# 1024-token attention: the value product takes four key tiles in every fourth step, and all long products come in two pieces in the steps between

## Chip, cores and metric

The kernel runs on one core of one Trainium2 chip. The metric is the device time of one execution in microseconds (us), from the core's first instruction to its last; lower is better.

## What is computed

The input is an image of 128 channels and 224 x 224 pixels. After a group norm it passes two transformer blocks and is added to the input. The first block attends inside 1024 windows of 7 x 7 tokens, the second inside 49 windows of 32 x 32 = 1024 tokens. The change concerns the second only. For each window (4 heads of 32 channels):

```python
qkv = (x @ qkv_w.T).reshape(B, N, 3, NUM_HEAD, hd).transpose(2, 0, 3, 1, 4)
attn = jnp.einsum('bhnd,bhmd->bhnm', q, k) * hd ** 0.5
attn = jax.nn.softmax(attn + bias[None], axis=-1)
out = jnp.einsum('bhnm,bhmd->bhnd', attn, v).transpose(0, 2, 1, 3).reshape(B, N, D)
net = out @ proj_w.T + proj_b + x
net = layernorm(net, ln_g, ln_b)
net = (net @ fc1_w.T + fc1_b) @ fc2_w.T + fc2_b + net
```

All of it is float32; q and k are split into a high and a low float16 part for the scores. The two products of the MLP have no nonlinearity between them, so the kernel has folded them into one 128 x 128 matrix.

## The kernel before

`build` runs four stages one after the other: setup, the 7 x 7 windows (`block_stage`), the 1024-token windows (`grid_stage`), and a last stage that turns the result and adds the input. The change is in `grid_stage`.

**Steps.** A window is worked off in 32 steps (`UNITS`), one for each of 8 query tiles and 4 heads. Every engine runs the same two loops, over the windows w and the steps s, unrolled in Python. The engines have no common clock: each works its own queue in order and waits on semaphores. In step s, the engines do this:

- TensorE (PE) turns the probabilities of unit s-3 with eight 128 x 128 transposes, four into each half of `t_ps` (L1038; the first four wait for ScalarE's copy of the unit before, the second four for VectorE's). Then it makes the scores of unit s (L1058, two products of 512 columns into one of two buffers of `s_ps`). Then it does one piece of a long product, if one is due, and the value product (L1081), if one is due.
- VectorE (DVE) copies the second half of `t_ps` to `g_probs_t` (L1192), then adds bias to the scores and takes the row's minimum (L1203), and after these it reads the result of a long product whose last piece stood in step s-1 (`turns_at(w, s - 1)`).
- ScalarE (ACT) copies the first half of `t_ps` (L1132), then takes the exponential of unit s-1 (L1141), and after that reads the result of a long product whose last piece stood in step s.

**The value product.** 256 queries (a group of 8 steps) are multiplied with 8 key tiles. The four heads go to four groups of 32 columns of the PE array at once. `KT_RUN = 2` key tiles are taken in each odd step: 8 products in the source, 16 instructions in the trace, since float32 takes two passes. `LAG = 11` says how many steps after a group's first unit its value product begins.

**Long products.** `GRID_TURNS` lists them with their half of the window and the window's offset: k and q (of w+1, taken from `m_ps` by ScalarE), v (of w+1, ScalarE), mn (the mean, ScalarE), var (the variance, ScalarE), pj (the projection, read as `g_z` by VectorE, L1172), y (the MLP, read as `g_y` by VectorE, L1180). `TURN_STEPS` gives the steps in which the pieces of each stand. All share one bank of PSUM, `m_ps`. So the first piece of each waits until the one before it in the list has been read (`tenant_before`; the semaphores `taken`, shown below as `g_took_...`). mn and var use 32-column groups too and stand behind the value product in their step.

**Other work.** VectorE also turns the tokens of window w+2 (`WIN_STEPS`, L1156) and multiplies a finished half of the output with the inverse row sums (`g_att`, kind "r", in steps `O_DONE`, 26 and 10 before). GpSimd (POOL) splits k and q, squares z, and makes `fin` from y. SyncE (SP) issues all DMAs of the stage in one queue: `restack` (16 DMAs each for k and q), the mean and the reciprocal deviation through DRAM and back to all partitions (`mean`, `spread_rstd`), the inverse row sums likewise (`inverse`), loads and stores.

Of the kernel before, what the change touches and what calls it, by code (L numbers as in the profile page):

```python
# [32 lines left out]
P = 128  # L33
# [24 lines left out]
NWIN = GN_ * GN_  # L58
QT = GT // P
UNITS = QT * NH  # L60
# [29 lines left out]
def spread(ap, dim, n):  # L90
# [8 lines left out]
KINDS = ("w", "mn", "var", "y", "k", "q", "r", "pj", "cz", "v", "o", "t")  # L99


GRID_TURNS = [("y", 0, -1, 0), ("k", 0, 1, 0), ("mn", 0, 0, 0), ("k", 1, 1, 0), ("pj", 1, -1, 0),
              ("q", 0, 1, 0), ("var", 1, -1, 0), ("y", 1, -1, 0), ("q", 1, 1, 0), ("v", 0, 1, 0),
              ("pj", 0, 0, 0), ("v", 1, 1, 0), ("var", 0, 0, 0)]

TURN_STEPS = [(0, 2), (4, 6), (7,), (8, 10), (12,), (14, 16), (17,), (18, 20), (22, 24), (26,), (28,), (30,), (31,)]
WIN_STEPS = [23, 31]
TILED = ("mn", "var")
KT_RUN = 2
BLOCK_TURNS = [("v", 0, UPS, 0), ("o", 0, -3, 1), ("cz", 0, -4, 2), ("t", 0, -2, 0), ("t", 1, -2, 3),  # L110
               ("k", 0, UPS, 1), ("var", 0, -4, 2), ("pj", 0, -3, 0), ("q", 0, UPS, 3), ("y", 0, -4, 2)]
GRID_PER = {kind: 1 if kind == "mn" else 2 for kind in KINDS}
# [682 lines left out]
def grid_stage(nc, own, net1, net2, inverses, token_rows, c):  # L795
# [93 lines left out]
        n %= UNITS  # L889
        return (v, n // GROUP, n % GROUP) if there(v, NWIN) else None  # L890

    O_DONE = [LAG + UNITS // 2 - 1, LAG - 1]
    INV_STEP = [UNITS // 2 + 2, 2]
    INV_BLOCKS = P // SQUARE

# [4 lines left out]
    with nc.Block() as block:  # L900
        @block.sync
        def _(sp):
            def load(w):

                if positive(w):
                    sp.wait_ge(win_made, 2 * w)
                for g in range(P // SQUARE):
                    first = ((w // GN_) * GW * HW + (w % GN_) * GW) * P + g * SQUARE
                    src = bass.AP(net1.tensor, first, [[P, GW], [HW * P, GW], [1, SQUARE]])
                    sp.dma_start(tokens[g * SQUARE:(g + 1) * SQUARE, :].rearrange("i (t j) -> i t j", j=SQUARE), src  # L910
                                 ).then_inc(tokens_in, 16)

            def store(w, half):
                sp.wait_ge(fin_done, count(w, half))
                dst = net2[:, bass.ds(w * GT + half * HALF, HALF)]
                sp.dma_start(dst, fin[:, half, :]).then_inc(stored[half], 16)

            def inverse(v, half):

                n = count(v, half)  # L920
                sp.wait_ge(inv_turned, n)
                for b in range(INV_BLOCKS):
                    dst = bass.AP(inverses.tensor, half * (UNITS // 2) * P + b * SQUARE, [[P, UNITS // 2], [1, SQUARE]])
                    sp.dma_start(dst, inv_t[b * SQUARE:b * SQUARE + UNITS // 2, half, :]).then_inc(inv_out, 16)
                sp.wait_ge(inv_out, 16 * INV_BLOCKS * n)
                if positive(n - 1):
                    sp.wait_ge(taken["r"], n - 1)
                for h in range(NH):
                    src = bass.AP(inverses.tensor, half * (UNITS // 2) * P + h * P, [[0, HD], [NH * P, QT // 2], [1, P]])
                    sp.dma_start(inv_all[HD * h:HD * (h + 1), :].rearrange("p (t q) -> p t q", q=P), src  # L930
                                 ).then_inc(inv_in, 16)

            def mean(w):

                sp.wait_ge(taken["mn"], w + 1)
                if positive(w):
                    sp.wait_ge(mean_in, 16 * w)
                sp.dma_start(token_rows[0, :].rearrange("(a t) -> a t", a=TILE_COLS),
                             mean_s[0:P:SQUARE, :]).then_inc(mean_out, 16)
                sp.wait_ge(mean_out, 16 * (w + 1))  # L940
                if positive(w):
                    sp.wait_ge(taken["pj"], 2 * w)
                sp.dma_start(res[:, :], bass.AP(token_rows.tensor, 0, [[0, P], [1, GT]])).then_inc(mean_in, 16)

            def spread_rstd(v, half):

                n = count(v, half)
                sp.wait_ge(rstd_made, n)
                if positive(n - 1):
                    sp.wait_ge(rstd_in, 16 * (n - 1))  # L950
                sp.dma_start(token_rows[1, 0:HALF].rearrange("(a t) -> a t", a=TILE_COLS),
                             rstd_s[0:P:SQUARE, :]).then_inc(rstd_out, 16)
                sp.wait_ge(rstd_out, 16 * n)
                if positive(n - 1):
                    sp.wait_ge(taken["y"], n - 1)
                sp.dma_start(rstd[:, :], bass.AP(token_rows.tensor, GT, [[0, P], [1, HALF]])).then_inc(rstd_in, 16)

            def body(w, wh, p):
                if there(w - 1, NWIN):
                    spread_rstd(w - 1, 0)  # L960
                    inverse(w - 1, 1)
                if there(w + 2, NWIN):
                    load(w + 2)
                if there(w - 1, NWIN):
                    store(w - 1, 0)
                if there(w + 1, NWIN):


                    sp.wait_ge(split_done, split_count("k", 1, w + 1))
                    restack(sp, kstack[1 - p], kh, kl, slice(0, GT), K_COPIES, k_stacked)  # L970
                if there(w, NWIN):
                    mean(w)
                if there(w - 1, NWIN):
                    spread_rstd(w - 1, 1)
                if there(w, NWIN):
                    inverse(w, 0)
                if there(w - 1, NWIN):
                    store(w - 1, 1)
                if there(w + 1, NWIN):
                    sp.wait_ge(split_done, split_count("q", 1, w + 1))  # L980
                    restack(sp, qstack[1 - p], qh, ql, slice(0, GT), Q_COPIES, q_stacked)

            load(0)
            over(sp, body)
            for half in range(2):
                sp.wait_ge(stored[half], 16 * NWIN)

        @block.tensor
        def _(t):
            def product(w, p, turn_at, kind, half, v, piece, pieces):  # L990
# [8 lines left out]
                if kind in ("k", "q"):  # L999
                    if kind == "k" and half == 0 and piece == 0:  # L1000
                        t.wait_ge(win_made, count(v, 1))
                    at = 0 if kind == "q" else P
                    mm = t.matmul(m_ps[:, to], qkv_t[:, at:at + P], win[1 - p][:, cols], start=True, stop=True)  # L1003
                elif kind == "v":
                    for n in range(QT // 2):
                        at = half * HALF + n * P
                        mm = t.matmul(m_ps[:, n * P:(n + 1) * P], win[1 - p][:, at:at + P],
                                      qkv_t[:, 2 * P:3 * P], start=True, stop=True)
                elif kind == "pj":
                    t.wait_ge(taken["r"], count(v, half))  # L1010
                    mm = t.matmul(m_ps[:, :], proj_t[:, :], att[:, :], start=True, stop=True)
                elif kind == "mn":
                    t.wait_ge(win_made, count(v, 1))
                    n = GT // TILE_COLS
                    for a in range(TILE_COLS):
                        mm = t.matmul(m_ps[SQUARE * a:SQUARE * (a + 1), 0:n], c["mean_w"][:, 0:SQUARE],
                                      win[p][:, a * n:(a + 1) * n], start=True, stop=True)
                elif kind == "var":
                    t.wait_ge(sq_made, count(v, half))
                    n = HALF // TILE_COLS  # L1020
                    for a in range(TILE_COLS):
                        mm = t.matmul(m_ps[SQUARE * a:SQUARE * (a + 1), 0:n], c["mean_w"][:, 0:SQUARE],
                                      sq[:, a * n:(a + 1) * n], start=True, stop=True)
                else:
                    mm = t.matmul(m_ps[:, to], mlp_t[:, :], z[:, to], start=True, stop=True)
# [208 lines left out]
        def _(g):  # L1234
# [26 lines left out]
                g.tensor_tensor(sq[:, :], z[:, :], z[:, :], ALU.mult).then_inc(sq_made, 1)  # L1261

            def body(w, wh, p):
                if there(w - 1, NWIN):
                    finish(w - 1, 0)
                if there(w + 1, NWIN):
                    split("k", 0, w + 1)
                    split("k", 1, w + 1)
# [1 line left out]
                    square(w - 1, 1)  # L1270
                if there(w + 1, NWIN):
                    split("q", 0, w + 1)
                if there(w, NWIN):

                    g.wait_ge(win_made, count(w, 1))
                    g.wait_ge(mean_in, 16 * (w + 1))
                    g.tensor_tensor(res[:, :], win[p][:, :], res[:, :], ALU.subtract).then_inc(res_made, 1)
                if there(w - 1, NWIN):
                    finish(w - 1, 1)
                if there(w + 1, NWIN):  # L1280
                    split("q", 1, w + 1)
                if there(w, NWIN):
                    square(w, 0)

            g.memset(row_inv[:, :, :], 0.0).then_inc(cleared, 1)
            over(g, body)
# [145 lines left out]
```

## Time and profile before

| | us |
|---|---|
| median of 3 runs | 4862.13 |
| lowest and highest | 4861.43, 4867.13 |
| the profiled execution | 4862.49 |
| its span, first to last instruction | 4860.2 |
| of it, first to last score product of the 1024-token windows | 1179.7 to 4629.4 |

The trace comes from the profiled execution. An engine's busy time is that in which at least one of its instructions runs. Matmuls overlap one another, and the trace gives each a modelled end, so the start of one and the start of the next tell more than the durations.

### The profile page before, as it was taken

Reading aid. Unit: us, or ns where it says so; the run is one execution under the profiler, and the core shown is the slowest. Engines: PE = TensorE matmul, PEld = TensorE weight load, DVE = VectorE, ACT = ScalarE, POOL = GpSimd, SP = SyncE. Lnnn points to the kernel's source line nnn. Section 1 sums busy time; section 2 is a strip of 40 time slices with the busy share of each in tenths; the row PEclk is TensorE's granted clock in tenths of the full one; section 3 lists DMA queues with packets and bytes.
Section 4 is the critical chain, followed back from the end, with each engine's and each line's share of the span. In section 5 each row is a group of like instructions: output and inputs, shape, how many; then the busy total and the mean of one; then the engine's idle time right before and its main releaser. Section 6 shows DMA issues by size and latency. Waiting matters only on the chain. (4 is left out here: it accounts for less than half of the span.)

```text
span 4860.2 us, 121617 instructions
## 1 busy us (share of the span) xinstructions
PE 4539.0 (93%) x46974; PEld 3162.7 (65%) x46974; DVE 4064.8 (84%) x6656; ACT 3787.3 (78%) x6727; POOL 1296.5 (27%) x968
## 2 busy tenths in 40 slices
PE   2899999996999999999999999999999999999943
PEld 1577777774666666666666666666666666666623
DVE  5688888884888888888888888888888888888823
ACT  0577777774888888888888888888888888888844
POOL 0455555552122122212212221121222122122100
PEclk7899999997999999999999999999999999999976
DMA  7566666662222222222222222222222222222168
GB/s 234 138 160 160 160 162 162 161 156 69 67 69 71 65 69 72 68 67 71 69 67 70 70 69 64 70 70 68 71 69 69 65 68 72 70 67 69 54 283 363
DMA packets 501725, 499.97 MB, mean 103 GB/s; under 512 B 283613, under 2 KB 402473, under 8 KB 498473
## 3 DMA queue, kind: packets, MB, share of 16 engines
q1 hardware_dynamic: 483752, 438.19, 33.8%
q10 hardware_dynamic: 16400, 28.38, 1.6%
q0 software_dynamic: 1008, 25.69, 1.3%
q8 instruction: 376, 6.16, 0.5%
q14 instruction: 189, 1.54, 0.1%
HBM read 208.21 MB, written 78.27 MB: 59 GB/s over the span
## 5 line engine op out<-in xcount | busy, mean ns | idle before, releaser
L1203 DVE CUSTOM_DVE_ANT_0 g_probs<-g_s_ps,gbias 128x1024 f32<-128x1024 f32 x1568 | 1905.0, 1215 | 28.8 <-PE g_s_ps L1058 26.4
L1141 ACT ACTIVATE g_probs<-g_probs,row_min 128x1024 f32<-128x1024 f32 x1568 | 1796.7, 1146 | 18.5 <-DVE row_min L1203 17.4
L1038 PEld LDWEIGHTS g_t_ps<-ident,g_probs 128*128 128x128 f32 x12544 | 1401.9, 141 | 419.3 <-issue 249.3
L1038 PE MATMUL g_t_ps<-ident,g_probs 128*128 128x128 f32 x12544 | 1672.3, 276 | 0.4 <-ACT g_probs L1141 0.2
L1192 DVE COPY g_probs_t<-g_t_ps 128x512 f32<-128x512 f32 x1568 | 1077.0, 687 | 370.0 <-PE g_t_ps L1038 368.8
L1132 ACT ACTIVATE g_probs_t<-g_t_ps 128x512 f32<-128x512 f32 x1568 | 933.6, 595 | 490.2 <-PE g_t_ps L1038 487.3
L1058 PE MATMUL g_s_ps<-g_kstack,g_qstack 128*128 128x512 f16 x3136 | 934.3, 380 | 15.3 <-DMA g_qstack<-g_ql 14.7
L1081 PE MATMUL g_o_ps<-g_probs_t,g_vals 128*32 128x256 f32 x12544 | 838.8, 385 | 23.3 <-DVE g_att L1165 22.9
L1081 PEld LDWEIGHTS g_o_ps<-g_probs_t,g_vals 128*32 128x32 f32 x12544 | 335.7, 109 | 487.4 <-issue 248.5
L1254 POOL TENSOR_SCALAR fin<-g_y,out_b_g 128x512 f32<-128x512 f32 x98 | 153.5, 1566 | 830.5 <-issue 812.9
L1058 PEld LDWEIGHTS g_s_ps<-g_kstack,g_qstack 128*128 128x128 f16 x3136 | 306.9, 98 | 34.8 <-DMA g_qstack<-g_ql 15.0
L1261 POOL TENSOR_TENSOR g_sq<-g_z 128x512 f32<-128x512 f32 x98 | 102.0, 1041 | 791.3 <-DVE g_z L1172 791.3
L789 POOL TENSOR_SCALAR done_strip<-y,out_b_b 128x392 f32<-128x392 f32 x128 | 209.2, 1634 | 354.6 <-DVE y L745 268.6
L1141 ACT ACTIVATION_READ_ACCUMULATOR g_probs<-g_probs,row_min 128x1 f32 x1568 | 300.6, 192 | 0.0
L1003 PE MATMUL g_m_ps<-win,qkv_t_g 128*128 128x256 f32 x784 | 241.9, 392 | 16.0 <-DVE win L1156 12.3
L641 ACT ACTIVATE vals<-m_ps 64x512 f32<-64x512 f32 x128 | 75.7, 592 | 201.7 <-PE m_ps L562 201.7
L772 POOL TENSOR_TENSOR shifted<-score,row_max 128x784 f32<-128x784 f32 x128 | 195.4, 1526 | 94.9 <-DVE row_max L712 94.9
L1244 POOL CAST g_kh<-g_kq 128x512 f16<-128x512 f32 x98 | 59.9, 611 | 571.6 <-ACT g_kq L1100 571.6
L1003 PEld LDWEIGHTS g_m_ps<-win,qkv_t_g 128*128 128x128 f32 x784 | 144.2, 192 | 94.3 <-DVE g_y L1180 25.2
L1374 PE MATMUL l_t_ps<-ident,mixed 128*128 128x128 f32 x392 | 71.8, 344 | 125.0 <-ACT mixed L1353 74.2
L1244 POOL CAST g_qh<-g_kq 128x512 f16<-128x512 f32 x98 | 59.9, 611 | 451.7 <-ACT g_kq L1100 451.7
L1353 ACT ACTIVATE mixed<-rows 128x896 f32<-128x896 f32 x56 | 95.8, 1843 | 101.8 <-PE l_t_ps L1374 51.4
(149 smaller groups left out, 5631.9 us busy)
## 6 DMA issues: line engine op xcount, KB each, us to landing
stack<-parts SPq DMA_DIRECT2D x1024, 98.0 KB, 2.3
chunk<-in_x SPq DMA_DIRECT2D x49, 512.0 KB, 8.2
strip<-in_x SPq DMA_DIRECT2D x32, 784.0 KB, 8.2
net<-done_strip SPq DMA_DIRECT2D x32, 784.0 KB, 4.4
tokens<-net SPq DMA_DIRECT2D x196, 128.0 KB, 2.7
g_kstack<-g_kh SPq DMA_DIRECT2D x392, 64.0 KB, 2.0
g_kstack<-g_kl SPq DMA_DIRECT2D x392, 64.0 KB, 2.0
g_qstack<-g_qh SPq DMA_DIRECT2D x392, 64.0 KB, 2.0
```

Of the source, the lines that this page charges most:

```text
L772: g.tensor_tensor(shifted[:, :, :], score[:, b, :, :], spread(row_max[:, b, :], 2, BT), ALU.subtract).then_inc(shift_done, 1)
L789: g.tensor_scalar(dst, y[:, b, :].rearrange("p (w r c) -> p w r c", r=BW, c=BW), c["out_b"]["b"][:, 0:1], None, ALU.add).then_inc(unit_don ...
L1003: mm = t.matmul(m_ps[:, to], qkv_t[:, at:at + P], win[1 - p][:, cols], start=True, stop=True)
L1038: mm = t.transpose(t_ps[:, k, m * P:(m + 1) * P], probs[:, u % BUFS, at:at + P], c["ident"][:, :])
L1058: mm = t.matmul(s_ps[:, b, k * 512:(k + 1) * 512], qstack[p][:, h, qt * P:(qt + 1) * P], kstack[p][:, h, k * 512:(k + 1) * 512], start=Tru ...
L1081: mm = t.matmul(o_ps[HD * h:HD * (h + 1), col:col + QG * P], vals[pv][:, kt, HD * h:HD * (h + 1)], probs_t[g % 2][:, h, kt, :], start=(kt ...
L1132: a.activation(probs_t[g % 2][:, h, 0:4, qi * P:(qi + 1) * P], t_ps[:, 0, :], ACT.Copy).then_inc(pt_copied[0], 1)
L1141: a.activation(of, of, ACT.Exp, bias=row_min[:, u % BUFS:u % BUFS + 1], scale=-1.0, accum_out=row_sum[:, v % 2, u:u + 1]).then_inc(exp_don ...
L1192: v_.tensor_copy(probs_t[g % 2][:, h, 4:8, qi * P:(qi + 1) * P], t_ps[:, 1, :].rearrange("p (k q) -> p k q", k=4)).then_inc(pt_copied[1], 1)
L1203: v_.tensor_tensor_reduce(probs[:, s % BUFS, :], s_ps[:, b, :], c["gbias"][:, h, at:at + GW, :].rearrange("p r c -> p (r c)"), 1.0, 3.0e38 ...
L1244: g.tensor_copy(hi[:, cols], kq[:, :]).then_inc(high_made, 1)
L1254: g.tensor_scalar(fin[:, half, :], y[:, :], c["out_b"]["g"][:, 0:1], None, ALU.add).then_inc(fin_done, 1)
```

## The change

1. `KT_RUN` goes from 2 to 4. The value product takes four key tiles (32 instructions in the trace) in steps 3, 7, 11, ..., 31, and none in the other odd steps. `O_DONE` becomes steps 23 and 7, those in which the last key tiles of a half are multiplied.
2. The long products get a new order and new steps, none of them in a step with a value product but for mn and var. v and pj come in two pieces, as k, q and y did before. y of the first half is now made in its own window, in steps 29 and 30, and no longer in steps 0 and 2 of the next.
3. `WIN_STEPS` goes from 23 and 31 to 28 and 30. The queues of SyncE and GpSimd are put into the order that goes with it.

```diff
-GRID_TURNS = [("y", 0, -1, 0), ("k", 0, 1, 0), ("mn", 0, 0, 0), ("k", 1, 1, 0), ("pj", 1, -1, 0),
-              ("q", 0, 1, 0), ("var", 1, -1, 0), ("y", 1, -1, 0), ("q", 1, 1, 0), ("v", 0, 1, 0),
-              ("pj", 0, 0, 0), ("v", 1, 1, 0), ("var", 0, 0, 0)]
-
-TURN_STEPS = [(0, 2), (4, 6), (7,), (8, 10), (12,), (14, 16), (17,), (18, 20), (22, 24), (26,), (28,), (30,), (31,)]
-WIN_STEPS = [23, 31]
+GRID_TURNS = [("k", 0, 1, 0), ("k", 1, 1, 0), ("mn", 0, 0, 0), ("pj", 1, -1, 0), ("q", 0, 1, 0),
+              ("q", 1, 1, 0), ("var", 1, -1, 0), ("v", 0, 1, 0), ("y", 1, -1, 0), ("v", 1, 1, 0),
+              ("pj", 0, 0, 0), ("var", 0, 0, 0), ("y", 0, 0, 0)]
+
+TURN_STEPS = [(0, 1), (2, 4), (7,), (8, 9), (10, 12), (13, 14), (15,), (16, 17), (18, 20), (21, 22), (24, 25), (27,),
+              (29, 30)]
+WIN_STEPS = [28, 30]
 TILED = ("mn", "var")
-KT_RUN = 2
+
+KT_RUN = 4
...
-    O_DONE = [LAG + UNITS // 2 - 1, LAG - 1]
+    O_DONE = [LAG + UNITS // 2 - KT_RUN, LAG - KT_RUN]
...
                 if there(w - 1, NWIN):
-                    spread_rstd(w - 1, 0)
                     inverse(w - 1, 1)
+                    store(w - 1, 0)
                 if there(w + 2, NWIN):
                     load(w + 2)
-                if there(w - 1, NWIN):
-                    store(w - 1, 0)
...
-                if there(w - 1, NWIN):
-                    store(w - 1, 1)
                 if there(w + 1, NWIN):
                     sp.wait_ge(split_done, split_count("q", 1, w + 1))
                     restack(sp, qstack[1 - p], qh, ql, slice(0, GT), Q_COPIES, q_stacked)
+                if there(w - 1, NWIN):
+                    store(w - 1, 1)
+                if there(w, NWIN):
+                    spread_rstd(w, 0)
...
-                    for n in range(QT // 2):
-                        at = half * HALF + n * P
-                        mm = t.matmul(m_ps[:, n * P:(n + 1) * P], win[1 - p][:, at:at + P],
+                    for m in range(piece * n // P, (piece + 1) * n // P):
+                        at = half * HALF + m * P
+                        mm = t.matmul(m_ps[:, m * P:(m + 1) * P], win[1 - p][:, at:at + P],
...
-                    mm = t.matmul(m_ps[:, :], proj_t[:, :], att[:, :], start=True, stop=True)
+                    mm = t.matmul(m_ps[:, to], proj_t[:, :], att[:, to], start=True, stop=True)
...
-                if there(w - 1, NWIN):
-                    finish(w - 1, 0)
...
                     split("q", 0, w + 1)
+                    split("q", 1, w + 1)
...
-                if there(w + 1, NWIN):
-                    split("q", 1, w + 1)
                 if there(w, NWIN):
                     square(w, 0)
+                    finish(w, 0)
```

**On PE, from the projection of the second half (L1011, now L1013) to the product behind it in the list.** Before, from the projection in step 12, with step 13 left out:

```order
L1011 MATMUL g_m_ps<-g_att,proj_t_g 128x512 [waits g_took_r,g_took_k]
...
L1038 MATMUL g_t_ps<-ident,g_probs 128x128 [waits g_pt_copied0,g_exp_done]
L1038 MATMUL g_t_ps<-ident,g_probs 128x128 x3
L1038 MATMUL g_t_ps<-ident,g_probs 128x128 [waits g_pt_copied1]
L1038 MATMUL g_t_ps<-ident,g_probs 128x128 x3
L1058 MATMUL g_s_ps<-g_kstack,g_qstack 128x512 [waits g_biased]
L1058 MATMUL g_s_ps<-g_kstack,g_qstack 128x512
L1003 MATMUL g_m_ps<-win,qkv_t_g 128x256 [waits g_took_pj]
```

After, steps 9 and 10:

```order
L1013 MATMUL g_m_ps<-g_att,proj_t_g 128x256 [waits g_took_r]
L1040 MATMUL g_t_ps<-ident,g_probs 128x128 [waits g_pt_copied0,g_exp_done]
L1040 MATMUL g_t_ps<-ident,g_probs 128x128 x3
L1040 MATMUL g_t_ps<-ident,g_probs 128x128 [waits g_pt_copied1]
L1040 MATMUL g_t_ps<-ident,g_probs 128x128 x3
L1060 MATMUL g_s_ps<-g_kstack,g_qstack 128x512 [waits g_biased]
L1060 MATMUL g_s_ps<-g_kstack,g_qstack 128x512
L1005 MATMUL g_m_ps<-win,qkv_t_g 128x256 [waits g_took_pj]
```

The product q, which waits for the projection to be read, stood two steps behind it and now stands in the very next step.

**On DVE, where that projection is read (L1174, `g_z`), after the change, steps 9 to 11.**

```order
L1194 COPY g_probs_t<-g_t_ps 128x4x128 [waits g_turned]
L1205 ISA g_probs,row_min<-g_s_ps,gbias 128x1024 [waits g_scored,g_turned]
L1205 ISA row_min 128x1
L1194 COPY g_probs_t<-g_t_ps 128x4x128 [waits g_turned]
L1205 ISA g_probs,row_min<-g_s_ps,gbias 128x1024 [waits g_scored,g_turned]
L1205 ISA row_min 128x1
L1174 SCALAR_TENSOR_TENSOR g_z<-g_m_ps,proj_b_g,g_res 128x512 [waits g_pe_y,g_pe_pj,g_res_made]
L1194 COPY g_probs_t<-g_t_ps 128x4x128 [waits g_group_done,g_turned]
```

The read of the projection stands behind the biased scores of step 10, which wait for the scores that PE makes in step 10.

## Rows read from the trace of the kernel before

**Rows 1.** Stretches: from:to, length; PE, PEld, DVE, ACT, POOL busy; clock, DMA share, GB/s.

```profile
1230.00:4500.00 3270.00, 3247.55 (x29818) 2249.45 (x29816) 2914.30 (x5001) 2768.45 (x4957) 678.45 (x600) 1.00 0.27 69
4500.00:4860.00 360.00, 214.05 (x1711) 151.21 (x1710) 181.78 (x268) 210.25 (x261) 30.44 (x28) 0.81 0.58 235
```

**Rows 2.** The same for the score products alone (L1058): PE and PEld.

```profile
1981.00:2051.60 70.60, 19.04 (x64) 6.26 (x64) 1.00 0.27 70
```

**Rows 3.** Timeline of PE, 2001 to 2006: start, us, engine, line, what.

```profile
2001.31 0.59 PE L1058 MATMUL g_s_ps<-g_kstack,g_qstack 128*128 128x512 f16 x2
2001.83 1.07 PE L1081 MATMUL g_o_ps<-g_probs_t,g_vals 128*32 128x256 f32 x16
2002.83 1.09 PE L1038 MATMUL g_t_ps<-ident,g_probs 128*128 128x128 f32 x8
2003.76 0.59 PE L1058 MATMUL g_s_ps<-g_kstack,g_qstack 128*128 128x512 f16 x2
2004.19 0.59 PE L1003 MATMUL g_m_ps<-win,qkv_t_g 128*128 128x256 f32 x2
2004.63 1.04 PE L1038 MATMUL g_t_ps<-ident,g_probs 128*128 128x128 f32 x8
2005.50 0.59 PE L1058 MATMUL g_s_ps<-g_kstack,g_qstack 128*128 128x512 f16 x2
```

**Rows 4.** Waits, 1400 to 4400 us: us in total, times, longest.

```profile
ACT g_probs_t L1132 <- PE g_t_ps L1038: 425.1, 723, 1.2
...
PE g_o_ps L1081 <- DVE g_att L1165: 19.6, 43, 0.8
```

**Rows 5.** Timeline, step 4: the first k piece behind the read of y.

```profile
2030.55 0.59 PE L1058 MATMUL g_s_ps<-g_kstack,g_qstack 128*128 128x512 f16 x2
...
2031.16 0.30 PEld L1003 LDWEIGHTS g_m_ps<-win,qkv_t_g 128*128 128x128 f32 x2 [0.52 <-DVE g_y L1180]
...
2031.70 1.04 PE L1038 MATMUL g_t_ps<-ident,g_probs 128*128 128x128 f32 x8
```

**Rows 6.** Timeline, steps 29 and 30: scores, biased scores, z, then v.

```profile
2014.83 0.59 PE L1058 MATMUL g_s_ps<-g_kstack,g_qstack 128*128 128x512 f16 x2
...
2015.64 1.22 DVE L1203 CUSTOM_DVE_ANT_0 g_probs<-g_s_ps,gbias 128x1024 f32<-128x1024 f32 x1
...
2016.78 0.75 DVE L1172 SCALAR_TENSOR_TENSOR g_z<-g_m_ps,proj_b_g,g_res 128x512 f32<-128x512 f32 x1
...
2017.72 1.05 PE L1007 MATMUL g_m_ps<-qkv_t_g,win 128*128 128x128 f32 x8
```

**Rows 7.** Timeline, step 21: scores, then the read of y.

```profile
1997.11 0.59 PE L1058 MATMUL g_s_ps<-g_kstack,g_qstack 128*128 128x512 f16 x2
...
1999.07 0.69 DVE L1180 TENSOR_TENSOR g_y<-g_m_ps,g_rstd 128x512 f32<-128x512 f32 x1
```

**Rows 8.** Timeline of ACT and DVE, 1999 to 2004.

```profile
1999.83 1.14 ACT L1141 ACTIVATE g_probs<-g_probs,row_min 128x1024 f32<-128x1024 f32 x1
...
2000.38 1.22 DVE L1203 CUSTOM_DVE_ANT_0 g_probs<-g_s_ps,gbias 128x1024 f32<-128x1024 f32 x1
...
2001.63 1.15 ACT L1141 ACTIVATE g_probs<-g_probs,row_min 128x1024 f32<-128x1024 f32 x1
...
2002.12 1.22 DVE L1203 CUSTOM_DVE_ANT_0 g_probs<-g_s_ps,gbias 128x1024 f32<-128x1024 f32 x1
...
2003.26 0.71 DVE L1156 STREAM_TRANSPOSE win<-tokens 128x512 f32<-128x512 f32 x1
2003.53 0.60 ACT L1132 ACTIVATE g_probs_t<-g_t_ps 128x512 f32<-128x512 f32 x1 [0.65 <-PE g_t_ps L1038]
...
2003.96 0.69 DVE L1192 COPY g_probs_t<-g_t_ps 128x512 f32<-128x512 f32 x1
```

**Rows 9.** Timeline: reciprocal deviation made, sent back to all partitions; below, that DMA's KB, landing.

```profile
2021.77 0.31 ACT L1120 ACTIVATE g_rstd_s<-g_lnv 128x128 f32<-128x128 f32 x1
...
2023.71 0.34 SPq L956 DMA_DIRECT2D g_rstd<-token_rows  x1
...
g_rstd<-token_rows SPq DMA_DIRECT2D x98, 256.0 KB, 3.1
```

## The prediction, as it stood before the changed kernel had run

> **What bounds the kernel now.** I read the stretches of the profile first. Between 1230 and 4500 us only the 1024-token windows run. PE is busy 3247.55 of 3270 us there, DVE 2914.30 (89%), ACT 2768.45 (85%), and PE's clock is at its upper level of 2.4 GHz (granted 1.00) throughout [rows 1]. A window takes 70.60 us: such a stretch holds exactly the 64 score products of 32 steps [rows 2]. Next come the waits: those that add up on ACT (425.1 us) and DVE end with PE's transposes, and PE's own are small [rows 4]. So PE sets the pace, and what counts is each start on PE against the next. DVE and ACT are not far behind it, though: their margin is 10 to 15%, and that is an average over steps.
>
> PE's timeline gives the price of each part of a step [rows 3]. Transposes in an undisturbed step: 2004.63 to 2005.50, 0.87 us. Scores: 2003.76 to 2004.19, 0.43. One piece of a long product (two passes): 2004.19 to 2004.63, 0.44. A step without a piece is 1.30, one with a piece 1.74. A value block of two key tiles, with what stands before and behind it, runs from 2001.31 to 2003.76, 2.45 in all.
>
> **Term 1, fewer value blocks: -2.2 us per window.** The four sets of passes of a value block (two key tiles, two passes, four heads side by side) need 4 x 0.22 = 0.87 us at the pitch of the k piece, so scores, block and transposes would take 0.43 + 0.87 + 0.87 = 2.17. They take 2.45. The 0.28 are paid around the block: scores 0.52 in place of 0.43, transposes 0.93 in place of 0.87, and about 0.12 inside it [rows 3]. 16 blocks become 8, with the same passes: -8 x 0.28 = -2.2. That this goes with the block and not with its length is an assumption; if it went with length, the term would be 0. mn and var stand behind a value block before and after, so nothing changes for them. v and pj have the same columns in two pieces as in one.
>
> **Term 2, two waits that go: -0.8.** The first k piece waited for the read of y: scores to transposes 1.15 us (2030.55 to 2031.70) and not 0.87 for scores and piece, so 0.28 [rows 5]. k now starts in step 0, and the y ahead of it is read in step 31, while the long value block runs. And the value product of step 11 waited for `g_att`, read in step 10: 19.6 us in 43 windows, 0.46 each [rows 4]. That read is now in step 7. Together -0.74, say -0.8 with the restart.
>
> **Term 3, two waits that come: +4.8.** All long products share the bank `m_ps`. DVE reads a projection or a y only in the step behind its last piece, and there behind the biased scores, which need PE's scores of that same step. Before, the next product stood two steps behind. Now q starts in step 10 behind a projection that ended in step 9, and v in step 21 behind a y that ended in step 20. PE executes in order, so transposes and scores of the next steps queue behind the waiting product; with them wait ACT and DVE. The trace has the whole chain. In step 29, scores at 2014.83, biased scores from 2015.64, z from 2016.78 to 2017.53, and the v product that waits for it starts at 2017.72. Right behind the scores it would have started at 2014.83 + 0.43 = 2015.26. The distance is 2.46 us [rows 6]. For y: scores at 1997.11, so the product could start at 1997.54; y is read by 1999.07 + 0.69 = 1999.76, 2.22 later, and up to 0.19 more until PE runs again (2017.72 less 2017.53): 2.2 to 2.4 [rows 6, 7]. I take 2.4 twice. Bounds: 2.2 and 2.5 each. Nothing on DVE can be earlier, since both reads stand behind scores that PE makes last.
>
> The Trainium skill (Perfetto Trace Analysis, Matmuls) speaks against such an order: independent groups should rotate through PSUM banks, so that the evacuation of one overlaps the next one's products. With a bank of its own for q and v, term 3 would be 0 and the sum -0.2 per window; the rows show one bank, and the sum goes by them.
>
> **Term 4, the pace between value steps: +2.8.** Work on PE is now bunched: a value step takes 0.87 + 0.43 + 8 x 0.22 + 0.28 = 3.3 us, the three others 1.30 or 1.74. ACT needs 1.80 per step (1999.83 to 2001.63), DVE 1.74 (2000.38 to 2002.12) [rows 8]. During the value step both catch up; they cannot work ahead, since their next copy needs the next transposes. In the three others PE may lead them by about 0.4: ACT's copy ends at 2004.13 and DVE's at 2004.65, and PE needs them at 2004.63 and, for the second four transposes, at 2004.63 + 0.44 = 5.07 [rows 3, 8]. So each group of three costs what ACT or DVE needs, less PE's own time, less 0.4. A read by ACT is as long as its copy, about 0.56; one by DVE is 0.6 to 0.7 [rows 8].
> - Steps 4 to 6: two have no piece. PE 1.74 + 2 x 1.30 = 4.34; ACT 3 x 1.80 + 0.56 (k) = 5.96. Cost 1.2.
> - Steps 28 to 30: PE 4.78; DVE 3 x 1.74 + 0.7 (win) = 5.92. Cost 0.7.
> - Steps 24 to 26: PE 4.78, ACT 5.40. Cost 0.2.
> - Steps 0 to 2, 12 to 14 and 16 to 18: PE 5.22, ACT 5.96. Cost 0.3 each, 0.9 in all; reads in the step ahead of a value step are free.
> - Steps 8 to 10 and 20 to 22: nothing beyond the waits of term 3, in which both engines catch up.
>
> Sum 3.0; I take 2.8, as the reads of term 3 free a little. Bounds: with a lead 0.2 larger in six groups it is 1.6, with one 0.2 smaller 4.0.
>
> **Moved at no cost.** The projection now waits for `g_att` in steps 8 and 24; DVE can read `o_ps` at the end of the value step, and PE has 1.30 us of transposes and scores before it asks: 0.69 for the read fits, with 0.3 to spare [rows 3]. SP's and POOL's queues: y of the first half is read in step 31 and needs `spread_rstd`, which took from 2022.08 to 2023.71 and 3.1 us more to land, 4.7 us [rows 9]. From var in step 27 to that read are steps 28 to 30 and DVE's part of 31, some 7 us. POOL's work (678 of 3270 us [rows 1]) has gaps everywhere. If that cover went, see the fourth rival.
>
> **The sum.** Per window -2.2 - 0.8 + 4.8 + 2.8 = +4.6 us. Both waits of term 3 exist in the 47 windows that have a neighbour on both sides: 47 x 4.6 = 216. The first and last window add about 2. On the profiled execution (4862.49, against a median of 4862.13) that gives 5080 us, +4.5%. With terms 3 and 4 at their lower ends it is +3.0 per window, 5005; at the upper ends +6.0, 5145. Both at one end at once is unlikely; I take 5020 to 5130.
>
> **Rivals.**
> - *PE has hidden slack; not slower.* PE's busy time is no proof of a limit, as matmul ends are modelled. If DVE were the bound (89% busy [rows 1]) and PE ran ahead of it, the new waits would be paid from the lead, and terms 1 and 2 would remain at most: -3.0 x 47, 4720 us. It decides at a lead of 2.4 us. The rows speak against it: PE may be 0.4 us ahead, and ACT and DVE wait for it, not it for them. Chance 3%. The Trainium skill states the general form of this doubt (Perfetto Trace Analysis, Identifying the Most-Contended Engine): matmul busy share is a poor measure for TensorE.
> - *The waits pay for the pace.* Terms 3 and 4 would overlap, and only one counts: term 4 is nothing, +1.8 x 47, 4947 us. For it: PE's loss in one step gives ACT and DVE time. Against it: the costly groups, steps 4 to 6 and 28 to 30, are not those with the waits. 6%.
> - *The clock falls.* Where PE was busy 214.05 of 360 us the granted clock was 0.81 on average [rows 1]. If each wait cost one step's PE time (1.74 us) again at 1.2 GHz, that is +3.5 x 47 more, 5245 us. Between 1230 and 4500 us it held 1.00 with waits of at most 0.8 us [rows 1, 4]; no row shows it with 2.4. 6%.
> - *The deviation comes late.* If `spread_rstd` met the 16 restack DMAs of q in SP's queue, y in step 31 would wait: at 1 us per window, 5127 us. 4%, beside a 2% remainder for mishaps in either direction.
> - That the change doesn't do what it says is excluded by the order of instructions, which shows the blocks of 16 products and the new neighbours.
>
> **How the numbers follow.** The forecast, 5080 us within 5020 to 5130, has 79%; the rivals 3, 6, 6 and 4%, and 2% remain. The same range is the one stated: what it leaves out, with the forecast's own tails, is about 2 in 10. A measurement of this kernel tells 0.2%, some 10 us, from no change. Faster by more: 3%. Within it: 2%. Slower: 95%.
>
> **What will show it.** Window length near 75.2 us in place of 70.60. PE waiting for `g_z` in step 10 and for `g_y` in step 21 for some 2.3 us each, near 100 us each over the stage. PE's share in the stage near 93%. Starts from scores through a value block of 32 to the next scores near 3.3 us apart; 3.5 or more would undo term 1. Waits of PE's transposes for ACT's and DVE's copies, in steps 6, 7 and 30 above all, which the trace before does not have. The prediction is wrong if the waits on `g_z` and `g_y` are under 1.5 us, or if a window is under 73 us.

## The result, and the profile after the change

| | median, us | against before, 95% interval |
|---|---|---|
| before (same chip) | 4862.51 | |
| changed | 5070.47 | 1.0427 (1.0412 to 1.0442) |

The change makes the kernel 208 us slower. The forecast was 5080, within 5020 to 5130. The profiled execution took 5069.53 us, its span was 5067.9.

First the same view as [rows 1], then that of [rows 2] for two neighbouring windows, score products alone:

```profile
1230.00:4700.00 3470.00, 3233.80 (x29951) 2326.46 (x29950) 2891.66 (x4993) 2720.36 (x4944) 675.18 (x600) 0.99 0.25 65
...
2445.79:2520.19 74.40, 19.04 (x64) 6.26 (x64) 1.00 0.26 65
2520.19:2596.26 76.07, 19.50 (x64) 6.37 (x64) 0.98 0.25 64
```

PE is busy 93% of the stage, where it was 99%. DVE is at 83%, ACT at 78%: no engine fills the time that PE gave up. And there are two kinds of window. Most take 74.40 us with the clock at its upper level. 19 of the 48 intervals between window starts are near 76.07, and in these the granted clock is below 1.00. Before, every window of the stage but the first was within 0.4 us of 70.60, at 1.00.

The waits between 1400 and 4500 us, as in [rows 4]:

```profile
ACT g_probs_t L1134 <- PE g_t_ps L1040: 500.6, 331, 3.3
DVE g_probs_t L1194 <- PE g_t_ps L1040: 474.4, 378, 3.0
...
PE g_m_ps L1005 <- DVE g_z L1174: 91.2, 42, 2.5
PE g_m_ps L1009 <- DVE g_y L1182: 86.4, 41, 2.4
```

PE waits 2.2 us for `g_z` and 2.1 us for `g_y`, once in every window. ACT and DVE then wait for PE: their single waits reach 3 us, where the longest was 1.2. The wait on `g_att` in step 11 is gone, and so is PE's on y ahead of the first k piece. The timeline of step 10 shows the chain that [rows 6] foretold:

```profile
1566.12 0.59 PE L1060 MATMUL g_s_ps<-g_kstack,g_qstack 128*128 128x512 f16 x2
...
1566.94 1.21 DVE L1205 CUSTOM_DVE_ANT_0 g_probs<-g_s_ps,gbias 128x1024 f32<-128x1024 f32 x1
...
1568.08 0.75 DVE L1174 SCALAR_TENSOR_TENSOR g_z<-g_m_ps,proj_b_g,g_res 128x512 f32<-128x512 f32 x1
...
1568.88 0.70 PE L1005 MATMUL g_m_ps<-win,qkv_t_g 128*128 128x256 f32 x2 [2.16 <-DVE g_z L1174]
...
1569.42 1.04 PE L1040 MATMUL g_t_ps<-ident,g_probs 128*128 128x128 f32 x8
1570.29 0.59 PE L1060 MATMUL g_s_ps<-g_kstack,g_qstack 128*128 128x512 f16 x2
1570.82 1.93 PE L1083 MATMUL g_o_ps<-g_probs_t,g_vals 128*32 128x256 f32 x32
1572.68 1.09 PE L1040 MATMUL g_t_ps<-ident,g_probs 128*128 128x128 f32 x8
1573.61 0.59 PE L1060 MATMUL g_s_ps<-g_kstack,g_qstack 128*128 128x512 f16 x2
```

Scores to scores, step 10 takes 1570.29 - 1566.12 = 4.17 us in place of 1.74: 2.43 for the wait and the restart behind it. Step 21 takes 4.12, 2.38 more. Step 11, with a block of four key tiles, takes 3.32. A step with two tiles took 2.45 [rows 3]; two of them, less a step without a piece (a bare step) of 1.30, are 3.60, so a merged block saves 0.28.

The pace between value steps is seen in the same execution, on PE and on ACT: steps 5 and 6 are bare and begin at 1555.49 and 1557.29.

```profile
1555.49 0.59 PE L1060 MATMUL g_s_ps<-g_kstack,g_qstack 128*128 128x512 f16 x2
1556.39 1.06 PE L1040 MATMUL g_t_ps<-ident,g_probs 128*128 128x128 f32 x8 [0.30 <-ACT g_probs_t L1134]
1557.29 0.59 PE L1060 MATMUL g_s_ps<-g_kstack,g_qstack 128*128 128x512 f16 x2
...
1558.90 0.59 PE L1060 MATMUL g_s_ps<-g_kstack,g_qstack 128*128 128x512 f16 x2
```

```profile
1555.65 0.59 ACT L1134 ACTIVATE g_probs_t<-g_t_ps 128x512 f32<-128x512 f32 x1
1556.13 1.15 ACT L1143 ACTIVATE g_probs<-g_probs,row_min 128x1024 f32<-128x1024 f32 x1
...
1557.26 0.59 ACT L1134 ACTIVATE g_probs_t<-g_t_ps 128x512 f32<-128x512 f32 x1
...
1558.87 0.60 ACT L1134 ACTIVATE g_probs_t<-g_t_ps 128x512 f32<-128x512 f32 x1
```

PE's two bare steps take 1.80 and 1.61 us, not 1.30, and it waits for ACT's copy. ACT goes from copy to copy in 1.61 us (1555.65, 1557.26, 1558.87), with no idle time. The prediction had read 1.80 from [rows 8]. The trace before shows the shorter need too, where ACT has a read to catch up with:

```profile
2004.02 1.14 ACT L1141 ACTIVATE g_probs<-g_probs,row_min 128x1024 f32<-128x1024 f32 x1
...
2005.15 0.59 ACT L1100 ACTIVATE g_kq<-g_m_ps 128x512 f32<-128x512 f32 x1
2005.63 0.60 ACT L1132 ACTIVATE g_probs_t<-g_t_ps 128x512 f32<-128x512 f32 x1
2006.11 1.16 ACT L1141 ACTIVATE g_probs<-g_probs,row_min 128x1024 f32<-128x1024 f32 x1
```

The exponential takes 1.13 us from start to start and the copy 0.48: 1.61 in all. The read adds 0.48.

Step 27 has a wait that the prediction did not have. The variance behind the value block needs GpSimd's square of z:

```profile
1607.40 1.93 PE L1083 MATMUL g_o_ps<-g_probs_t,g_vals 128*32 128x256 f32 x32
...
1608.21 1.04 POOL L1263 TENSOR_TENSOR g_sq<-g_z 128x512 f32<-128x512 f32 x1 [11.09 <-DVE g_z L1174]
...
1609.40 0.43 PE L1024 MATMUL g_m_ps<-g_sq,mean_w 128*32 128x128 f32 x8
```

The square ends at about 1609.25, and the product follows at once. Scores to scores, step 27 takes 3.81 us, and step 15, with the other variance and the same block, 3.54: 0.27 lost per window.

What the clock does shows in one slow window, in stretches around step 21 (columns as in [rows 1]), with PE's timeline below:

```profile
1440.00:1445.00 5.00, 2.90 (x22) 2.14 (x20) 4.17 (x7) 3.53 (x6) 0.00 (x0) 1.00 0.29 79
1445.00:1448.00 3.00, 3.00 (x13) 2.75 (x14) 0.10 (x1) 0.95 (x2) 1.57 (x1) 0.51 0.44 106
1448.00:1453.00 5.00, 5.00 (x55) 3.48 (x54) 4.26 (x7) 3.09 (x7) 0.00 (x0) 0.95 0.41 101
```

```profile
1444.97 1.18 PE L1009 MATMUL g_m_ps<-qkv_t_g,win 128*128 128x128 f32 x4 [2.10 <-DVE g_y L1182]
1445.95 1.92 PE L1040 MATMUL g_t_ps<-ident,g_probs 128*128 128x128 f32 x8
1447.65 1.00 PE L1060 MATMUL g_s_ps<-g_kstack,g_qstack 128*128 128x512 f16 x2
1448.49 0.61 PE L1009 MATMUL g_m_ps<-qkv_t_g,win 128*128 128x128 f32 x4
```

The granted clock was 1.00 in the five microseconds with the wait of 2.10 us. Right behind it, it fell to half, 1.2 GHz: the eight transposes took 1.70 us from start to the scores' start, and not 0.87. A moment later it was back. That cost 76.07 - 74.40 = 1.67 us, in 19 windows.

So the loss per window is 74.40 - 70.60 = 3.8 us: +4.8 for the two waits, +1.9 for the pace, +0.3 for step 27, -2.3 for eight blocks fewer, -0.8 for the two old waits. That makes 3.9, read step by step, 0.1 more than the windows differ by. 47 x 3.8 = 179; the first window adds 1, the clock 19 x 1.67 = 32. The sum is 212 us; counted from the first window, the last one starts 211 us later than before.

### The profile page after: what moved, and what is told of

It is laid out like the page before. It is cut to its first block and busy times, and to the rows that moved or that the text cites. A ratio compares the mean times of both kernels' runs of the same rounds, so it can differ in the third digit from the quotient of the medians.

```text
span 5067.9 us, 122009 instructions
## 1 busy us (share of the span) xinstructions
PE 4527.9 (89%) x47170; PEld 3249.0 (64%) x47170; DVE 4048.0 (80%) x6656; ACT 3742.5 (74%) x6727; POOL 1292.3 (25%) x968
## 5 line engine op out<-in xcount | busy, mean ns | idle before, releaser
L1083 PE MATMUL g_o_ps<-g_probs_t,g_vals 128*32 128x256 f32 x12544 | 757.9, 382 | 0.9 <-DVE g_probs_t L1194 0.9
L1083 PEld LDWEIGHTS g_o_ps<-g_probs_t,g_vals 128*32 128x32 f32 x12544 | 367.9, 109 | 368.3 <-issue 146.0
L1009 PE MATMUL g_m_ps<-qkv_t_g,win 128*128 128x128 f32 x784 | 134.0, 298 | 100.4 <-DVE g_y L1182 99.0
L1009 PEld LDWEIGHTS g_m_ps<-qkv_t_g,win 128*128 128x128 f32 x784 | 124.6, 207 | 149.3 <-DVE g_y L1182 122.2
L1374 PE MATMUL l_t_ps<-ident,mixed 128*128 128x128 f32 x392 | 70.7, 340 | 124.8 <-ACT mixed L1353 73.8
L723 DVE TENSOR_TENSOR probs<-expd,row_inv 128x784 f32<-128x784 f32 x128 | 169.9, 1327 | 4.6 <-PE m_ps L594 0.2
```

The source lines that it names most:

```text
L723: v.tensor_tensor(probs[:, 1 - b, :, :, 0:BT].rearrange("p n h m -> p h n m"), expd[:, 1 - b, :, :].rearrange("p (h n) m -> p h n m", h=NH ...
L1009: mm = t.matmul(m_ps[:, m * P:(m + 1) * P], win[1 - p][:, at:at + P], qkv_t[:, 2 * P:3 * P], start=True, stop=True)
L1083: mm = t.matmul(o_ps[HD * h:HD * (h + 1), col:col + QG * P], vals[pv][:, kt, HD * h:HD * (h + 1)], probs_t[g % 2][:, h, kt, :], start=(kt ...
```

## The experiments

The theory was that two waits on reads of the shared bank, with the clock that falls behind them, make the loss, and that the value blocks of four tiles in themselves gain a little and lose it by the pace. Its rival: the bunching costs, whatever the waits. Eight kernels were run, each timed against the kernel before on the same chip.

### Both waits made shorter

```diff
-TURN_STEPS = [(0, 1), (2, 4), (7,), (8, 9), (10, 12), (13, 14), (15,), (16, 17), (18, 20), (21, 22), (24, 25), (27,),
+TURN_STEPS = [(0, 1), (2, 4), (7,), (8,), (10, 12), (13, 14), (15,), (16, 17), (18, 20), (22,), (24, 25), (27,),
```

> The changed kernel with the projection in one piece in step 8 and the second half of v in one piece in step 22: each of the two products now has one more step between it and the read it waits for. Theory (the waits on g_z and g_y and the clock that falls behind them make the loss): the two steps with a wait cost 1.3 us less each, 74.4 - 2.6 = 71.8 us per window, a wait of some 0.9 us is left in steps 10 and 22, the clock stays at its upper level: about 4916 us. Rival (the loss comes from bunching the value product, through ScalarE's and VectorE's pace): ScalarE and VectorE are no faster, so the waits turn into waits for their copies and the time stays within 20 us of 5070.

Measured: 4916.39 us, 1.0117 (1.0100 to 1.0134). One window, columns as in [rows 1]:

```profile
2462.31:2534.09 71.78, 69.57 (x648) 49.19 (x647) 62.48 (x111) 58.91 (x107) 14.65 (x13) 1.00 0.27 68
```

The windows are within 0.4 us of 71.78, but for the first and the last, and the clock stays at 1.00. PE's waits for `g_z` and `g_y` are at most 1.0 us. 154 of the 208 us are gone with two numbers: 126 by the waits (48 x 2.62), the rest by the clock. The rival falls.

### Only one of the two waits

```diff
-... (21, 22), (24, 25) ...
+... (22,), (24, 25) ...
```

> The changed kernel with only the second half of v moved to one piece in step 22; the wait on g_z in step 10 stays as it was. Theory: 1.3 us per window less, 61 us, and if the clock falls behind the wait of step 21 only, another 30 us: about 4980 us with the clock at its upper level throughout. Rival on the clock (it falls behind either wait): it falls as often as before, now behind step 10, and the time is about 5009.

```diff
-... (8, 9), (10, 12) ...
+... (8,), (10, 12) ...
```

> The changed kernel with only the projection of the second half moved to one piece in step 8; the wait on g_y in step 21 stays. Theory: 61 us less, and the clock still falls behind step 21 in about every second or third window: about 5009 us. Rival (one wait of 2.3 us in a window is not enough for the clock to fall, it takes both): about 4980.

Measured: 5040.2 us (1.0371, 1.0354 to 1.0388) with the wait on `g_z` kept, 5040.4 (the same ratio) with that on `g_y`. Both theories on the clock missed. The waits themselves go as expected: an undisturbed window is 73.12 us, 1.3 less than 74.40. But more windows are disturbed than with both waits: 37 and 38 of 48, where it was 19. Two windows of the first kernel, score products alone:

```profile
2433.16:2506.28 73.12, 19.03 (x64) 6.26 (x64) 1.00 0.26 66
2506.28:2581.00 74.72, 19.50 (x64) 6.37 (x64) 0.98 0.25 65
```

Either wait alone can make the clock fall, and the number of falls is not the number of waits. Nor does each wait bring its own falls: in the changed kernel, 18 of the 19 begin in step 21 and one in step 10; with the wait of step 10 alone, all 37 begin there or at the start of step 11. With 61 us expected from the shorter wait, 30 came, since 18 more windows pay 1.6 each.

### Four tiles alone, in the old order

```diff
-KT_RUN = 2
+KT_RUN = 4
...
-    O_DONE = [LAG + UNITS // 2 - 1, LAG - 1]
+    O_DONE = [LAG + UNITS // 2 - KT_RUN, LAG - KT_RUN]
```

> The kernel before with KT_RUN = 4 and the read of the output in steps 23 and 7, and nothing else: the old order and steps of the long products. Theory: terms 1 and 2 give 2.2 + 0.5 us per window, the pace between value steps takes back more, since odd steps between are now without a piece, and short waits of some 0.9 us on reads in steps 14, 22 and 30 come: near 72.1 us per window, 4935 us (4880 to 4980). Rival (value blocks of four tiles cost nothing but save their switches): 4862 - 130 = 4730 us.

Measured: 4947.39 us, 1.0182 (1.0165 to 1.0199), with windows of 72.35 us at full clock. The merged block alone, in the old steps, makes the kernel slower. The old steps of the long products leave steps between value blocks bare, and such a step takes 1.44 us, not 1.30. They also have three waits of 0.7 us (30.4, 29.3 and 27.1 us in some 42 windows); from scores to scores, each of the three steps is 0.9 to 1.0 longer.

### Tokens turned in the value steps

Based on the kernel with both waits short:

```diff
-WIN_STEPS = [28, 30]
+WIN_STEPS = [27, 31]
```

> The kernel both_waits_short with the tokens of window w+2 turned in VectorE's steps 27 and 31, beside the value product, in place of 28 and 30. Theory (term 4: a read on VectorE in the first of three steps between value steps is paid by TensorE beyond its lead of some 0.4 us): step 29 goes from 2.34 us to 1.74, 0.6 us x 48 = 29 us less than 4916: 4887 us. Rival (what is lost in step 29 is no wait for VectorE): 4916, no change.

Measured: 4888.3 us, 1.0055 (1.0040 to 1.0071), 28 us less than 4916.39. PE in step 29, first with [28, 30], then with [27, 31]:

```profile
2527.13 0.59 PE L1060 MATMUL g_s_ps<-g_kstack,g_qstack 128*128 128x512 f16 x2
2527.56 0.59 PE L1027 MATMUL g_m_ps<-g_z,mlp_t_g 128*128 128x256 f32 x2
2527.99 0.60 PE L1040 MATMUL g_t_ps<-ident,g_probs 128*128 128x128 f32 x4
2528.97 0.66 PE L1040 MATMUL g_t_ps<-ident,g_probs 128*128 128x128 f32 x4 [0.38 <-DVE g_probs_t L1194]
2529.47 0.59 PE L1060 MATMUL g_s_ps<-g_kstack,g_qstack 128*128 128x512 f16 x2
```

```profile
2514.42 0.60 PE L1060 MATMUL g_s_ps<-g_kstack,g_qstack 128*128 128x512 f16 x2
2514.85 0.60 PE L1027 MATMUL g_m_ps<-g_z,mlp_t_g 128*128 128x256 f32 x2
2515.28 1.04 PE L1040 MATMUL g_t_ps<-ident,g_probs 128*128 128x128 f32 x8
2516.16 0.59 PE L1060 MATMUL g_s_ps<-g_kstack,g_qstack 128*128 128x512 f16 x2
```

Scores to scores 2.34 us became 1.74. In the first, PE's second four transposes wait for DVE's copy, which stands behind the turned tokens. This is the part of term 4 in steps 28 to 30 on its own: 0.6 us per window for one DVE operation in the wrong step.

### One wait longer

Based on the kernel that keeps the wait on `g_z`, with a new tile `g_spare`:

```diff
                     v_.nop(nofuse=True)
+                    if half == 1:
+                        v_.scalar_tensor_tensor(spare[:, :], m_ps[:, :], c["proj_b"]["g"][:, 0:1],
+                                            res[:, half * HALF:(half + 1) * HALF],
+                                            ALU.add, ALU.add)
                     v_.scalar_tensor_tensor(z[:, :], m_ps[:, :], c["proj_b"]["g"][:, 0:1],
```

> The kernel z_wait_kept with VectorE doing the operation of g_z twice for the second half, the first time into a spare tile, so that the wait of step 10 is 0.7 us longer. Theory: 0.7 x 48 = 34 us more than 5040, and the clock falls in nearly every window instead of three of four, up to 16 more: 5074 to 5090 us. Rival (the clock falls by something else than the length of the wait): 34 us at most, with no more falls than before.

Measured: 5092.73 us, 1.0476 (1.0460 to 1.0492), 52 us more than 5040.2 and 3 above the expected range. The wait is now 2.82 us, and what follows it runs slowly:

```profile
2552.90 0.70 PE L1006 MATMUL g_m_ps<-win,qkv_t_g 128*128 128x256 f32 x2 [2.82 <-DVE g_z L1179]
2553.43 1.32 PE L1041 MATMUL g_t_ps<-ident,g_probs 128*128 128x128 f32 x8
2554.54 1.06 PE L1061 MATMUL g_s_ps<-g_kstack,g_qstack 128*128 128x512 f16 x2
2555.53 1.08 PE L1084 MATMUL g_o_ps<-g_probs_t,g_vals 128*32 128x256 f32 x8
```

Every window of the steady stretch takes 75.1 us or more, against 73.12 + 0.7 = 73.8 if the clock had held; it fell in 47 of 48, where it was 37. So the longer wait brings more falls, and the rival is out. Over all kernels, none fell with waits up to 1.0 us. The length is not all: the changed kernel has a wait of 2.2 us in step 10 too, and the clock fell behind it once.

### A wait put into the kernel before

One number changed, with blocks of two tiles and the old order as they were:

```diff
-TURN_STEPS = [(0, 2), (4, 6), (7,), (8, 10), (12,), (14, 16), (17,), (18, 20), (22, 24), (26,), (28,), (30,), (31,)]
+TURN_STEPS = [(0, 2), (4, 6), (7,), (8, 10), (12,), (13, 16), (17,), (18, 20), (22, 24), (26,), (28,), (30,), (31,)]
```

> The kernel before with one number changed: the first piece of q's first half in step 13, right behind the projection of step 12, in place of 14. Theory: TensorE waits for g_z in step 13, 2.4 us x 47 = 113 us, 4975 us; and where the clock falls behind it, 1.6 us each, up to 5050. Rival (the wait costs only together with value blocks of four tiles, since two-tile blocks leave TensorE slack): within 20 us of 4862.

Measured: 5039.87 us, 1.0367 (1.0351 to 1.0382).

```profile
2536.72 0.59 PE L1058 MATMUL g_s_ps<-g_kstack,g_qstack 128*128 128x512 f16 x2
2539.47 0.70 PE L1003 MATMUL g_m_ps<-win,qkv_t_g 128*128 128x256 f32 x2 [2.15 <-DVE g_z L1172]
2540.10 1.53 PE L1081 MATMUL g_o_ps<-g_probs_t,g_vals 128*32 128x256 f32 x16
2541.56 1.97 PE L1038 MATMUL g_t_ps<-ident,g_probs 128*128 128x128 f32 x8
2543.32 0.93 PE L1058 MATMUL g_s_ps<-g_kstack,g_qstack 128*128 128x512 f16 x2
```

One product that starts one step too early costs 178 us, without any block of four tiles: some 2.5 us x 47 = 117 for the wait, and some 60 for the clock, since 37 of 48 windows are 1.5 us longer than the rest. The wait is enough by itself.

### Four tiles without the waits

Based on the changed kernel, the long products in another order, so that nothing starts right behind a projection or a y (of the first two lists and `WIN_STEPS`, only the new lines are printed):

```diff
+GRID_TURNS = [("k", 0, 1, 0), ("k", 1, 1, 0), ("q", 0, 1, 0), ("mn", 0, 0, 0), ("pj", 1, -1, 0),
+              ("q", 1, 1, 0), ("var", 1, -1, 0), ("v", 0, 1, 0), ("v", 1, 1, 0), ("y", 1, -1, 0),
+              ("pj", 0, 0, 0), ("var", 0, 0, 0), ("y", 0, 0, 0)]
+TURN_STEPS = [(0, 2), (4, 5), (6,), (7,), (8, 9), (12, 14), (15,), (16, 18), (20, 21), (22,), (24, 25), (27,),
+              (28, 30)]
+WIN_STEPS = [27, 31]
...
                     split("k", 1, w + 1)
+                    split("q", 0, w + 1)
                 if there(w - 1, NWIN):
                     square(w - 1, 1)
                 if there(w + 1, NWIN):
-                    split("q", 0, w + 1)
                     split("q", 1, w + 1)
```

> The value product in four tiles as in the changed kernel, but the long products in an order and in steps in which no product starts in the step behind a projection or y of the same three: q of the first half moves to step 6, the projection of the second half stands in 8 and 9 with nothing in 10, y of the second half in step 22 ahead of the value step, tokens turned in steps 27 and 31; GpSimd splits q's first half ahead of the square. Theory: terms 1 and 2 remain whole (-2.2 - 0.8), the waits are nothing, and the pace costs some 0.9: 68.5 us per window, 4762 us, faster than both kernels. Rival (blocks of four tiles cost more by the pace than their switches save, whatever the steps): 4862 or more.

Measured: 4767.36 us, 0.9805 (0.9792 to 0.9819): faster than the kernel before by 1.9%, and than the changed one by 6.0%.

```profile
2411.04:2479.67 68.63, 68.57 (x646) 49.16 (x645) 62.37 (x110) 59.68 (x107) 14.66 (x13) 1.00 0.28 71
```

PE is busy 68.57 of 68.63 us, and no wait for `g_z` or `g_y` is left. Terms 1 and 2 are -3.1; the window is 2.0 shorter than 70.60, so about 1.1 is still lost. Six bare steps take 1.44 or 1.45 us and not 1.30, 0.9 in all, and step 27 takes 3.81 as in the changed kernel.

## Why the prediction was right, and where it was not

The total came within 10 us, but two of its parts were off and cancelled.

- **What bounds the kernel: right.** What PE lost in its steps showed in the length of the window, and the 10 to 15% that ACT and DVE had to spare absorbed nothing of the two waits.
- **Term 1, -2.2: right.** The merged value step takes 3.32 us (3.3 forecast), so the 0.28 go with the block. Eight of them give 2.3. The assumption behind it holds: what is paid is paid per block, not per tile. The Trainium skill (TensorEngine Tiling (Array Packing), Key Properties) states that a change of the tiling mode drains TensorE. The trace fits that, with 0.28 us per block of 32-column products; the drain itself is not seen in it.
- **Term 2, -0.8: right.** Both old waits are gone from PE's rows in the view of waits.
- **Term 3, +4.8: right,** 2.43 and 2.38 us. The kernel with shorter waits and the one with a wait put into the kernel before show it from both sides.
- **Term 4, +2.8: mis-sized, it is 1.9.** The step that failed is ACT's need per step. 1.80 us was read from a stretch in which ACT kept pace with PE, and the small gaps between its instructions are not idle time that the profile lists. Pushed, it goes in 1.61, and a read costs 0.5. Steps 4 to 6 cost 0.8 and not 1.2, and the three groups with a piece in every step together 0.2 and not 0.9. Steps 28 to 30, where DVE binds, were right: 0.7 forecast, 0.14 + 0.60 measured, and shown by moving the tokens. PE's 1.30 for a bare step was a sum and not a row; no bare step in any run took less than 1.44, and no run shows what holds it.
- **"Moved at no cost": wrong in one place.** The variance in step 27 waits for GpSimd's square, 0.27 us per window. That GpSimd's work has gaps everywhere does not say that it is done in time.
- **The clock: the sum took it as constant, and that was wrong.** The rival had 6%, with a fall behind each wait in each window and 3.5 us per window. It came true for 19 falls in 48 windows, 0.7 us per window. That made up for term 4, by luck: 3.8 + 0.7 = 4.5, against 4.6.
- **Rivals that fell.** Hidden slack on PE, and waits that pay for the pace: steps 5, 6 and 29 lost time in the same windows as steps 10 and 21. The late deviation: DVE waits for no DMA in the stretch from 1400 to 4500 us.

**Open.** Why the kernel with two waits has 19 falls and those with one have 37 and 38. The waits are equally long in the three, but they lie at other places and the windows have other lengths, and no run varied that alone. So it is not shown either why the wait in step 10 brought one fall beside the other wait and 37 without it.

## What to carry to other kernels

Where several products share one PSUM bank, the distance to the next product has to be counted to the end of the read, on the queue of the engine that reads: here the read stood behind work that itself needed PE's next step, so a product one step behind cost 2.4 us of PE, and one two steps behind at most 0.3 with a value block of two tiles between, and 0.9 to 1.0 with a bare step between. Put the reader's work into the step in which PE has its longest block, and the product after it behind that. An engine's need per step should be read where it is pushed, with its start-to-start times, not where it follows another.

## What was not expected of the hardware

- PE's granted clock falls to half behind a wait of 2.1 us in an otherwise full stretch, for long enough to cost 1.5 to 1.7 us. With waits up to 1.0 us it never fell, with 2.8 us it fell in 47 of 48 windows. A wait of PE can thus cost 1.7 times its length.
- The falls do not add up over waits: one wait of 2.1 to 2.2 us per window gave 37 or 38 of 48 windows with a fall, two gave 19. So two kernels that differ by 61 us of waiting differ by 30 us of time.
